# The last residual add of a group on DVE, its statistics as units of their own, masks moved, the last group by halves, a new order of units

### Which function is being tuned?

```python
# attention (H=12 heads, HD=32)
scores = q @ k.T / sqrt(HD) + beta * adj ; masked where adj == 0
x1 = layernorm(x + softmax(scores) @ v)
# two graph layers
h = x1
for l in range(2):
    m_left, m_right, h_lin = h @ W_left[l].T, h @ W_right[l].T, h @ W_lin[l].T + b_lin[l]
    u = (h @ m_left.T) * triu(adj) + (h @ m_right.T) * triu(adj, 1).T      # over sqrt(384) in the exponent
    e = exp(u / sqrt(384)) * adj
    h = relu(ln(e / (sum(e) + 1e-10) @ h_lin) * ln_a[l] + ln_b[l])       # ln divides by std + 1e-3
out = layernorm(x1 + h)
```

### What was edited?

Of the three residual adds of a group (O 0, 1, 2), the last is done on DVE, right after the product that it adds, and no longer on POOL. The statistics of the thirds 0 and 1, which were part of DVE's units O 1 and O 2, are units of their own (J), so that the lists can place them. In the last group the transposes of x1 and their split (d) go by halves of two graphs, and the end of the second half (g) goes graph by graph with a store for each. POOL's masks (R) stand elsewhere in its list. All lists, of the opening, the middle and the closing, are in a new order.

```diff
 # DVE
                                       rden[:, c % 2, :].unsqueeze(2).to_broadcast([P, GB * HPC, HD]),
                                       ALU.mult).then_inc(att_ok, 1)
-                    if c > 0:
-                        stats0(g, c - 1)
+                    if c == DC - 1:
+                        eng.wait_ge(att_ok, (g + 1) * DC)
+                        eng.wait_ge(ld_xn, (g + 1) * 16)
+                        cols = slice(c * P, (c + 1) * P)
+                        eng.tensor_tensor(xn[:, :, cols], xn[:, :, cols], att.rearrange("p (b e) -> p b e", b=GB),
+                                          ALU.add).then_inc(res0_last_ok, 1)
+                elif u[0] == "J":
+                    stats0(g, u[1])
 # the middle, TensorE
-        (0, ("K", 0)), (-1, ("N", 1, 0)), (-1, ("N", 1, 1)), (0, ("T", 0)), (-1, ("N", 1, 2)), (0, ("T", 1)),
-        (-1, ("N", 1, 3)), (0, ("T", 2)), (0, ("T", 3)), (-1, ("N", 1, 4)), (0, ("K", 1)), (0, ("V", 0)),
-        (-1, ("N", 1, 5)), (-1, ("H", 1, 0)), (0, ("T", 4)), (0, ("O", 0)), (0, ("T", 5)), (-1, ("U", 1, 0)),
+        (0, ("K", 0)), (-1, ("N", 1, 0)), (-1, ("N", 1, 1)), (0, ("T", 0)), (-1, ("N", 1, 2)), (-1, ("N", 1, 3)),
+        (0, ("T", 1)), (0, ("T", 2)), (0, ("T", 3)), (-1, ("N", 1, 4)), (0, ("K", 1)), (0, ("V", 0)),
+        (-1, ("N", 1, 5)), (0, ("T", 4)), (0, ("O", 0)), (-1, ("H", 1, 0)), (0, ("T", 5)), (-1, ("U", 1, 0)),
...
-        (0, ("N", 0, 4)), (0, ("N", 0, 5)), (1, ("B", 0)), (0, ("H", 0, 0)), (0, ("U", 0, 0)), (0, ("H", 0, 1)),
-        (0, ("H", 0, 2)), (0, ("H", 0, 3)), (0, ("U", 0, 1)), (0, ("C", 0, 0)), (0, ("C", 0, 1)), (1, ("B", 1)),
+        (0, ("N", 0, 4)), (0, ("N", 0, 5)), (0, ("H", 0, 0)), (1, ("B", 0)), (0, ("H", 0, 1)), (0, ("H", 0, 2)),
+        (0, ("U", 0, 0)), (0, ("H", 0, 3)), (0, ("U", 0, 1)), (0, ("C", 0, 0)), (0, ("C", 0, 1)), (1, ("B", 1)),
 # the middle, DVE, around the end of the attention
-        (-1, ("H", 1, 3)), (0, ("Q", 10)), (0, ("Q", 11)), (-1, ("E", 1, 1)), (0, ("O", 2)), (0, ("X", 0)),
-        (-1, ("C", 1, 0)), (-1, ("C", 1, 1)), (0, ("X", 1)), (-1, ("C", 1, 2)), (-1, ("C", 1, 3)), (-1, ("F", 0)),
+        (0, ("Q", 9)), (0, ("Q", 10)), (-1, ("H", 1, 3)), (0, ("Q", 11)), (0, ("J", 1)), (0, ("O", 2)),
+        (0, ("X", 0)), (-1, ("E", 1, 1)), (-1, ("C", 1, 0)), (0, ("X", 1)), (-1, ("C", 1, 1)), (-1, ("C", 1, 2)),
 # the middle, POOL and the loads
-        (-1, ("I", "x1")), (0, ("I", "keep")), (1, ("P", 2)), (0, ("O", 1)), (0, ("O", 2)), (0, ("X", 0)),
-        (0, ("R", 0)), (-1, ("F", 0)), (-1, ("F", 10)), (0, ("Y", 0)), (1, ("I", "adj")), (-1, ("I", "store")),
+        (-1, ("I", "x1")), (0, ("O", 1)), (0, ("X", 0)), (-1, ("F", 0)), (0, ("I", "adjT")), (-1, ("F", 10)),
+        (0, ("R", 0)), (-1, ("I", "store")), (1, ("I", "adj")), (0, ("Y", 0)), (0, ("I", "keep")),
 # the closing, TensorE: transposes by halves
-        (-1, ("C", 1, 3)), (0, ("D", 0)), (0, ("D", 1)), (0, ("D", 2)), (0, ("n", 0, 0, 0)), (0, ("n", 0, 0, 1)),
+        (-1, ("C", 1, 3)), (0, ("d", 0, 0)), (0, ("d", 0, 1)), (0, ("d", 1, 0)), (0, ("d", 0, 2)), (0, ("d", 1, 1)),
+        (0, ("d", 1, 2)), (0, ("n", 0, 0, 0)), (0, ("n", 0, 0, 1)), (0, ("n", 0, 1, 0)), (0, ("n", 0, 0, 2)),
 # the closing, DVE: the end graph by graph
-        (0, ("f", 0, 3)), (0, ("c", 1, 1, 0)), (0, ("c", 1, 1, 1)), (0, ("f", 1, 0)), (0, ("f", 0, 4)),
-        (0, ("f", 1, 1)), (0, ("f", 1, 2)), (0, ("f", 1, 3)), (0, ("f", 1, 4)), (0, ("f", 0, 5)), (0, ("f", 1, 5)),
+        (0, ("f", 0, 3)), (0, ("c", 1, 1, 0)), (0, ("g", 0, 0)), (0, ("c", 1, 1, 1)), (0, ("f", 0, 4)),
+        (0, ("g", 1, 0)), (0, ("g", 0, 1)), (0, ("g", 0, 2)), (0, ("g", 1, 1)), (0, ("f", 0, 5)), (0, ("g", 1, 2)),
+        (0, ("g", 0, 3)), (0, ("g", 1, 3)),
 # the stores of the last group
-                    eng.wait_ge(half_out[p], 2)
-                    eng.dma_start(out_d[g][:, 2 * p:2 * p + 2, :], cs[:, 2 * p:2 * p + 2, 0:D]).then_inc(st_out, 16)
+                    if u[1] == 0:
+                        eng.wait_ge(half_out[0], 2)
+                        eng.dma_start(out_d[g][:, 0:2, :], cs[:, 0:2, 0:D]).then_inc(st_out, 16)
+                    else:
+                        b = 1 + u[1]
+                        eng.wait_ge(end_out[b - 2], 1)
+                        eng.dma_start(out_d[g][:, b:b + 1, :], cs[:, b:b + 1, 0:D]).then_inc(st_out, 16)
```

More of the change, by code:

```diff
@@ L402, in graph_blocks @@
         res0_ok = sem("res0_ok")
+        res0_last_ok = sem("res0_last_ok")
         st0_ok = sem("st0_ok")
@@ L450, in graph_blocks @@
             for n in ("c_mm", "c_sb", "st", "mv", "sc", "sd", "y", "yT", "h1", "h1_hi", "h1_lo"))
+        half_d_mm, half_d_hi, half_d_lo = ([sem(f"half_{n}{p}") for p in range(2)] for n in ("d_mm", "d_hi", "d_lo"))
+        end_chain, end_sd, end_rs, end_out = ([sem(f"end_{n}{i}") for i in range(2)] for n in ("chain", "sd", "rs", "out"))
         half_fa, half_fb, half_res, half_stf, half_mvf, half_vef, half_rsf, half_out = (
-            [sem(f"half_{n}{p}") for p in range(2)] for n in ("fa", "fb", "res", "stf", "mvf", "vef", "rsf", "out"))
+            [sem(f"half_{n}{p}") for p in range(1)] for n in ("fa", "fb", "res", "stf", "mvf", "vef", "rsf", "out"))
         out_ok = sem("out_ok")
@@ L489, in graph_blocks @@
         half_u_bank = [bank_u, bank_s2]
+        half_d_banks = [(bank_o, bank_s2, bank_s3), (bank_s0, bank_s1, bank_u)]
         half_w_banks = [(bank_u, bank_o, bank_s3), (bank_s2, bank_o, bank_s3)]
@@ L592, in unit @@
                 if u[0] == "st":
-                    p = u[1]
-                    eng.wait_ge(half_out[p], 2)
-                    eng.dma_start(out_d[g][:, 2 * p:2 * p + 2, :], cs[:, 2 * p:2 * p + 2, 0:D]).then_inc(st_out, 16)
+                    if u[1] == 0:
[5 more added lines that the diff above has]
+                        eng.dma_start(out_d[g][:, b:b + 1, :], cs[:, b:b + 1, 0:D]).then_inc(st_out, 16)
                 elif u[0] == "G":
@@ L614, in _ @@
             over_turns(eng, unit, opening_others(), middle_others(), closing_others())
-            eng.wait_ge(st_out, 16 * (G + 1))
+            eng.wait_ge(st_out, 16 * (G + 2))
         @block.gpsimd
@@ L625, in _, with end_unit @@
                               base=0, pattern=[[-1, P]], channel_multiplier=1).then_inc(const_done, 1)
+            def end_unit(u):
+                h = G - 1
+                i, step = u[1:]
+                graph = slice(2 + i, 3 + i)
+                if step == 0:
+                    eng.wait_ge(end_chain[i], 2)
+                    eng.tensor_tensor(sc[:, 1, graph], sc[:, 0, graph], half[:, 1, graph],
+                                      ALU.pow).then_inc(end_sd[i], 1)
+                else:
+                    eng.wait_ge(end_chain[i], 11)
+                    eng.tensor_tensor(rsf[:, 1, graph], rsf[:, 0, graph], half[:, 0, graph],
+                                      ALU.pow).then_inc(end_rs[i], 1)
             def half_unit(u):
@@ L644, in unit @@
                 h = g
-                if u[0] in "yf":
+                if u[0] == "g":
+                    end_unit(u)
+                elif u[0] in "yf":
                     half_unit(u)
@@ L709, in half_unit @@
                 h = G - 1
-                if u[0] == "n":
+                if u[0] == "d":
+                    p, c = u[1:]
+                    eng.wait_ge(half_d_mm[p], c + 1)
+                    eng.wait_ge(hl_mm, h * (L * GB))
+                    eng.wait_ge(u_mm, h * (2 * L))
+                    eng.activation(hT_hi[:, c, cols_of(p)], half_d_banks[p][c][:, 0:2 * N],
+                                   ACT.Copy).then_inc(half_d_hi[p], 1)
+                elif u[0] == "n":
                     l, p, k = u[1:]
@@ L744, in unit @@
                 h = g
-                if u[0] in "necw":
+                if u[0] in "dnecw":
                     half_unit(u)
@@ L786, in unit @@
                     eng.wait_ge(o_mm, g * DC + c + 1)
-                    if some(n := g * DC + c):
-                        eng.wait_ge(res0_ok, n)
+                    if c > 0:
+                        eng.wait_ge(res0_ok, g * (DC - 1) + c)
+                    elif some(g):
+                        eng.wait_ge(res0_last_ok, g)
                     eng.activation(oT[:, :], bank_o[:, :], ACT.Copy).then_inc(oT_ok, 1)
@@ L855, in make_bias, with end_unit @@
                                          op0=ALU.mult, op1=ALU.add).then_inc(bias_ok, 1)
+            def end_unit(u):
+                h = G - 1
+                i, step = u[1:]
+                b = 2 + i
+                graph = slice(b, b + 1)
+                if step == 0:
+                    eng.wait_ge(half_st[1], 3 + i)
+                    eng.wait_ge(half_y[1], i + 1)
+                    eng.bn_aggr(mv1[:, b, :], st1[:, b, :]).then_inc(end_chain[i], 1)
+                    eng.wait_ge(end_chain[i], 1)
+                    eng.tensor_scalar(sc[:, 0, graph], mv1[:, graph, 1], float(D) / (D - 1), None,
```

(67 more changed lines are left out.)

### Where does the old version spend its time?

The page is one execution under the profiler, slowest core; times in us unless marked ns, Lnnn a source line. Parts: engine busy times, 40 slices in busy tenths (PEclk is TensorE's granted clock), DMA queues, the critical chain, the costliest instruction groups (busy, mean ns, idle before and its releaser), DMA issues.

```text
span 1463.5 us, 29936 instructions
## 1 busy us (share of the span) xinstructions
PE 1419.7 (97%) x10252; PEld 1208.6 (83%) x10252; DVE 1216.1 (83%) x2651; ACT 698.3 (48%) x1654; POOL 228.9 (16%) x208
## 2 busy tenths in 40 slices
PE   7999999999999999999999999999999999999896
PEld 6787887888888888888888888888888888878785
DVE  6796788887888888888888888878888887888886
ACT  5573264462734527264362644627355272643621
POOL 3221012020110301103021110301103011020110
PEclk9999999999999999999999999999999999999998
DMA  6110211101111110211101111101111102111000
GB/s 210 55 39 22 79 45 59 65 29 50 43 57 64 57 44 20 68 54 57 64 28 50 43 57 64 47 32 43 57 64 57 64 0 79 43 57 43 30 23 22
DMA packets 27396, 76.50 MB, mean 52 GB/s; under 512 B 2784, under 2 KB 15072, under 8 KB 27360
## 3 DMA queue, kind: packets, MB, share of 16 engines
q1 hardware_dynamic: 27360, 76.04, 14.9%
HBM read 51.65 MB, written 24.38 MB: 52 GB/s over the span
## 4 chain that ended last, share of the span: by engine, by line
PE 88%; DVE 6%; POOL 3%; issue 2%; ACT 1%; DMA 0%; SPq 0%; POOLq 0%; DVEq 0%; ACTq 0%
PE bank_n L1216 44%; PE bank_s L1216 14%; PE bank_u L1455 9%; PE bank_s L1361 6%; PE bank_s L1354 4%; PE bank_n L1465 3%; PE bank_o L1374 3%; DVE xn L1061 2%; PE bank_o L1382 1%; POOL xn L670 1%; POOL rs L677 1%; DVE st L1137 1%; PE bank_s L1394 1%; DVE oT L1043 1%; DVE mv L1054 1%
## 5 line engine op out<-in xcount | busy, mean ns | idle before, releaser
L774 ACT ACTIVATE pr<-pr,nmax 128x128 f32<-128x128 f32 x768 | 240.5, 392 | 61.7 <-DVE nmax L1028 59.9
L1216 PE MATMUL bank_n<-hT_hi,w_hi 128*128 128x512 f32 (+1 forms) x576 | 232.5, 404 | 2.5 <-DVE hT_lo L1130 1.4
L1216 PE MATMUL bank_n<-hT_hi,w_lo 128*128 128x512 f32 (+1 forms) x576 | 224.7, 390 | 0.0
L1216 PE MATMUL bank_n<-hT_lo,w_hi 128*128 128x512 f32 (+1 forms) x576 | 224.1, 389 | 0.0
L804 ACT ACTIVATE nT_hi<-bank_n 128x512 fp32r<-128x512 f32 x180 | 107.3, 596 | 183.5 <-PE bank_n L1216 183.0
L1072 DVE TENSOR_TENSOR nT_lo<-bank_n,nT_hi 128x512 fp32r<-128x512 f32 x180 | 124.0, 689 | 80.6 <-ACT nT_hi L804 80.5
L670 POOL TENSOR_TENSOR xn<-xn,oT 128x512 f32<-128x512 f32 x48 | 61.8, 1289 | 594.8 <-DVE oT L1043 594.8
L1023 DVE SCALAR_TENSOR_TENSOR pr<-bank_s,bias 128x512 f32<-128x512 f32 x192 | 131.4, 684 | 16.8 <-PE bank_s L1354 7.5
L1028 DVE TENSOR_REDUCE nmax<-pr 128x4 f32<-128x512 f32 x192 | 131.8, 686 | 6.6
L1216 PEld LDWEIGHTS bank_n<-hT_hi,w_hi 128*128 128x128 f32 x576 | 108.8, 189 | 30.4 <-issue 4.7
L1216 PE MATMUL bank_n<-w_hi,hT_hi 128*128 128x384 f32 x372 | 130.0, 349 | 0.0
(11 more groups left out here) (195 smaller groups left out, 3172.8 us busy)
## 6 DMA issues: line engine op xcount, KB each, us to landing
xn<-xn_in SPq DMA_DIRECT2D x16, 768.0 KB, 5.7
cs<-xT_in SPq DMA_DIRECT2D x15, 768.0 KB, 4.4
out_dram<-xn SPq DMA_DIRECT2D x15, 768.0 KB, 3.6
pr<-out_dram SPq DMA_DIRECT2D x15, 768.0 KB, 5.2
out_dram<-cs SPq DMA_DIRECT2D x15, 768.0 KB, 3.9
adj<-adj_in SPq DMA_DIRECT2D x16, 256.0 KB, 3.6
adjT<-adjT_in SPq DMA_DIRECT2D x16, 256.0 KB, 2.7
hl<-wl_in SPq DMA_DIRECT2D x2, 576.0 KB, 4.6
```

What stands on the lines that cost most here:

```text
L774: last = eng.activation(pr[:, q % 3, b, :], pr[:, q % 3, b, :], ACT.Exp, bias=nmax[:, q % 3, b:b + 1])
L1216: last = eng.matmul(out, a(c), b(c), start=(c == 0 and n == 0), stop=(c == DC - 1 and n == 2))
```

### What were the times without the change?

| | |
|---|---|
| time, median of 3 runs | 1466.99 us (1465.68 to 1467.59) |
| the profiled execution: its own time, its span | 1465.2 us, 1463.5 us |
| busy: PE, DVE, ACT, POOL | 1419.7, 1216.1, 698.3, 228.9 us |
| granted TensorE clock, mean | 0.994 |
| the chain that ended last, by engine | PE 88%, DVE 6%, POOL 3%, issue 2%, ACT 1% |
| POOL's residual add (L670), 48 times | 1289 ns each |

### Did it help?

Faster: a run takes 1.1% less time than it did.

The kernel after takes 1450.07 us (median of 4 runs, 1449.76 to 1451.69), the one before 1466.41 us beside it: a ratio of 0.9893, 95% interval 0.9878 to 0.9908. That is 16 us less, twice the 8 us of the forecast. The profiled execution has a span of 1447.9 us.

The account below looks back on a forecast made before the run. The prediction took TensorE to bound the kernel. Middle about 4.5 us, closing 2.5 us and opening 1 us summed to 8 us, giving 1459 us, range 1453 to 1465.

Parts of the forecast that it names:

- the 8 us of the forecast: Whole kernel: the predicted gain, summed from middle about 4.5, closing 2.5 and opening 1 us, giving 1459 us.
- TensorE bounds the kernel: Middle loop: TensorE is busy 87.50 of 88.00 us in one turn.
- its wait for x1: TensorE's wait for the normalized xn: 7.2 us over 15 waits, longest 1.8 us in the last group.
- The wait is 0.4 us a turn: Middle loop: TensorE waits about 0.4 us for xn in each turn but the last group's; it should vanish.
- the 13 turns of the middle give 4.5 us: Middle loop: 13 turns each gain 0.35 us, about 4.5 us in all.
- half a microsecond a turn is all there is to win: Middle loop: reordering has only half a microsecond per turn to win, since TensorE is busy 87.50 of 88.00 us.
- the 0.35 us a turn of the forecast: Middle loop: the gain claimed for each of 13 turns, where TensorE waits about 0.4 us.
- The add on DVE takes 0.85 us off the chain: Attention product to statistics: the add on DVE costs about 0.70 us without a hop; gap falls to about 0.75 us.
- the 1.60 us of the forecast: Kernel before: gap between the product's end and the statistics, 943.52 less 941.92.
- Closing 2.5 us, opening 1 us: Ends: closing gains 2.5 us by the add, halves and graphs; opening, idle mostly for first loads, gains 1 us.
- The other side: Middle loop: new order makes TensorE wait 0.4 us more per turn for DVE, costing 5 us, about 1472 us; slower 0.10.

### Why was the prediction right in direction and half in size?

The main cause of the outcome is a chain over DVE and POOL, from the attention product to the normalized x1, that held up TensorE by about 0.9 us in every turn of the loop over 13 of the 16 groups. Two delays on it were taken away. POOL's masks ran beside the normalization and slowed its first two operations from 0.48 to 0.79 us; moving them in the old kernel and nothing else brought 8.2 us (1458.18 us, ratio 0.9947, 0.9930 to 0.9963). The last residual add was on POOL; the new kernel with it back there takes 1459.0 us, 9 us more. With both put into the new kernel (two masks beside the normalization, the add on POOL) it takes 1466.27 us, the time of the old one (ratio 1.0003, 0.9993 to 1.0012).

- **TensorE bounds the kernel, and what can be won is its wait for x1.** Right. PE's recorded wait for the normalized x1 fell from 7.2 us to 0.2 us, and the turn is now TensorE's work without a gap.
- **The wait is 0.4 us a turn, so the 13 turns of the middle give 4.5 us.** This step failed: the middle gave 12.0 us, 0.92 us a turn. The 0.4 us is the row of PE alone. Four transposes each waited for one graph's normalization, and the ends of matmuls are modelled in the profile, so nearly half of the loss was entered as busy: a turn of 88.51 us had 88.01 us of "busy" PE, and the same matmuls later needed 87.57 us. The weight loads' row for the same wait had 21.6 us in 58 waits, 1.6 us in one turn. The statement that half a microsecond a turn is all there is to win came from the same busy time. The page "Perfetto Trace Analysis" of the Trainium skill, in its opening note, calls matmul busy time a bad metric of how close a kernel is to its limit, "because matmuls are pipelined". This trace agrees that it is a bad one: the 0.44 us of a turn stood there as busy.
- **The move of the masks had no term.** It was the larger hole in the reasoning: 0.61 us a turn. With two masks beside the normalization of the new kernel, and nothing else, a turn took 88.13 us, 0.38 us less than before; once the masks were moved, the rest of the change brought 0.31 us (87.90 to 87.59 us). So the 0.35 us a turn of the forecast is about what the add and the order gave without the masks' move. That is in part luck, for it was capped by a wait of 0.4 us where 0.92 us were lost. The profile before could have shown the masks' price: in a turn the four normalizations took 2.27 us, in the last group, where no masks ran beside them, 1.66 us. A longer neighbour delays more: in the opening a normalization that starts 0.07 us after a POOL subtraction of 2.52 us takes 2.67 us instead of 0.48.

```profile
62.80 2.52 POOL L651 TENSOR_TENSOR w_lo<-hl,w_hi 128x1152 fp32r<-128x1152 f32 x1
62.87 2.67 DVE L1061 TENSOR_SCALAR xn<-xn,mv,rs 128x384 f32<-128x384 f32 x1 [0.67 <-POOL rs L677]
```

The Trainium skill, page "SBUF — State Buffer", section "SBUF: two separate sides", says that GpSimd shares a port pair with DVE operations in a 2-port mode or with two SBUF inputs, and that the pair is "an exclusive lock, not a bandwidth split", held for the whole instruction. The traces agree in part: the delay grows with what is left of POOL's operation, but it is shorter (2.19 of 2.45 us here, 0.31 of 0.57 us beside the mask). No run shows in which mode the normalization runs; that this port is the cause is not shown.

- **The add on DVE takes 0.85 us off the chain, for its hop to POOL goes.** The size was 0.55 us (from the end of the product to the statistics of the last third, 1.40 us to 0.85); the 1.60 us of the forecast was counted to the second of four statistics (943.52), the first began at 943.31. The gain holds only in the new order. In the old order, with the masks moved, the add on DVE brought nothing: 1461.5 us with the statistics of the second third behind it, 1458.25 us with them ahead of the product, against 1458.18 us with the add on POOL. POOL's add had hidden 0.78 us of those statistics, and ahead of the product DVE had only some 0.2 us to spare.
- **Closing 2.5 us, opening 1 us.** Near: 2.2 and 1.45 us by the traces. How much of either belongs to the ends by halves and graphs was not tried alone.
- **The other side, an order that makes TensorE wait for a busier DVE.** It did not come: DVE's busy time rose from 973.0 to 986.3 us in the 13 turns and TensorE's idle time there fell from 6.5 to 0.25 us.

### What carries over to other kernels?

When several small matmuls each wait for their own piece, read the wait at the weight loads and compare the stretch between two fixed units; the busy time of the matmuls hides it. For every operation on the critical path look at its single durations: one that is slower in some groups than in others may have a neighbour that slows it, and moving the neighbour, to where it slows something that the bottleneck does not wait for, may be the cheapest change there is. Moving an operation to a busier engine paid here only where that engine's work around it was moved away as well.

### What did the runs show of the hardware?

A normalization of 128x384 on DVE (one tensor in and one out, both in SBUF, the core's main memory) took 0.47 to 0.48 us alone and 0.78 to 0.79 us beside POOL masks of 128x512; the second mask took 0.75 us beside it and 0.64 us without. The first normalization was held up by 0.31 us, while 0.57 us of the mask's recorded time were still to come, so the hold ends before the recorded end of POOL's operation. DVE's subtractions that read PSUM, the memory that TensorE writes, were not slowed: with the masks moved in the old kernel, two of them (128x512) took 1.28 us beside a mask, as they do without one. A residual add of 128x512 took 1.29 us on POOL and 0.69 us on DVE.
